# Leaving out the dummy matrix products inside the stream of a spectral filter

**Profiler page.** One profiled execution on the slowest core, in us unless ns is written; L12 is line 12 of the kernel. 1 busy time (PEld: TensorE's weight loads), 2 busy tenths in 40 slices (PEclk: granted clock), 3 DMA queues, 4 the chain that ended last, 5 costly groups with the idle time before them and its releaser, 6 DMA issues.

```text
span 1383.9 us, 32120 instructions
## 1 busy us (share of the span) xinstructions
PE 1180.1 (85%) x13876; PEld 777.1 (56%) x13876; DVE 923.2 (67%) x1525; ACT 316.4 (23%) x833; POOL 0.2 (0%) x4
## 2 busy tenths in 40 slices
PE   7888888988898888888888898888888888889865
PEld 3564655655565564655656565554654646556553
DVE  0476685667758576685667757577585776766677
ACT  2221312222131221322222132221322213232210
POOL 0000000000000000000000000000000000000000
PEclk9999999999999999999999999999999999999998
DMA  9969999999999999999999999999999999999949
GB/s 360 395 231 415 399 410 412 392 415 394 416 409 401 411 394 413 397 410 408 390 406 393 416 399 389 398 381 414 408 390 395 391 414 406 403 412 396 414 176 363
DMA packets 148699, 540.94 MB, mean 391 GB/s; under 512 B 16848, under 2 KB 17232, under 8 KB 148432
## 3 DMA queue, kind: packets, MB, share of 16 engines
q1 hardware_dynamic: 148560, 538.89, 97.9%
HBM read 270.39 MB, written 268.44 MB: 389 GB/s over the span
## 4 chain that ended last, share of the span: by engine, by line
PE 47%; DMA 25%; DVE 20%; ACT 4%; issue 3%; SPq 1%; DVEq 0%
PE ps L482 14%; DMA x_slots<-in_x 12%; DMA out<-x_slots 12%; DVE x_slots L720 9%; PE ps L421 7%; PE ps L463 5%; PE ps L583 5%; PE ps L534 4%; PE ps L445 3%; PE ps L439 3%; PE ps L543 2%; ACT image L651 2%; DVE spectrum L836 2%; PE ps L554 1%; PE ps L566 1%
## 5 line engine op out<-in xcount | busy, mean ns | idle before, releaser
L720 DVE TENSOR_TENSOR x_slots<-ps,x_slots 128x1024 f32<-128x1024 f32 x512 | 604.0, 1219 | 159.5 <-PE ps L482 159.5
L482 PE MATMUL ps<-room,w_out_sb 32*128 32x256 f32 x4096 | 296.8, 402 | 105.9 <-DVE x_slots L720 104.8
L421 PE MATMUL ps<-x_slots,w_in_sb 128*32 128x256 f32 x4096 | 288.9, 390 | 30.3 <-DMA x_slots<-in_x 28.8
L482 PEld LDWEIGHTS ps<-room,w_out_sb 32*128 32x128 f32 x4096 | 195.2, 185 | 193.5 <-issue 187.8
L612 ACT COPY projected<-ps 128x256 f32<-128x256 f32 x256 | 95.4, 372 | 423.3 <-PE ps L421 423.3
L421 PEld LDWEIGHTS ps<-x_slots,w_in_sb 128*32 128x32 f32 x4096 | 101.9, 109 | 141.1 <-DMA x_slots<-in_x 51.2
L445 PE MATMUL ps<-mats_sb 128*128 128x256 bf16 x1028 | 156.1, 279 | 4.3 <-DMA mats_sb<-in_mats 4.3
L463 PE MATMUL ps<-mats_sb,spectrum 128*128 128x128 f32 x1024 | 146.0, 286 | 4.6 <-DVE spectrum L836 4.6
L463 PEld LDWEIGHTS ps<-mats_sb,spectrum 128*128 128x128 f32 x1024 | 126.4, 194 | 32.3 <-issue 23.2
L713 DVE TENSOR_TENSOR image<-image,ps 128x128 f32<-128x128 f32 x128 | 50.5, 395 | 131.5 <-PE ps L439 131.4
L439 PE MATMUL ps<-mats_sb,projected 128*128 128x128 f32 x512 | 112.9, 303 | 20.1 <-ACT projected L612 17.6
(11 more groups left out here) (54 smaller groups left out, 547.2 us busy)
## 6 DMA issues: line engine op xcount, KB each, us to landing
x_slots<-in_x SPq DMA_DIRECT2D x512, 512.0 KB, 10.1
out<-x_slots SPq DMA_DIRECT2D x512, 512.0 KB, 9.6
bin_counts_sb<-in_bin_counts SPq DMA_DIRECT2D x1, 1150.5 KB, 16.8
mats_sb<-in_mats SPq DMA_DIRECT2D x1, 482.0 KB, 3.6
w_out_sb<-in_w_out_t SPq DMA_DIRECT2D x8, 16.0 KB, 10.1
theta_sb<-in_theta SPq DMA_DIRECT2D x1, 65.0 KB, 9.0
reach_sb<-in_reach SPq DMA_DIRECT2D x1, 65.0 KB, 11.0
w_in_sb<-in_w_in_t SPq DMA_DIRECT2D x1, 16.0 KB, 3.3
```

Source lines behind the costliest of these rows:

```text
L421: mm = nc.tensor.matmul(pj[BAND * j:BAND * j + BAND, :], w_in_sb[:, k, :], xs[:, b.slot(t), k, 2 * W * rows:2 * W * rows + 2 * W], start=( ...
L482: mm = nc.tensor.matmul(expanded[n % 3][:, bank, columns], w_out_sb[rows, e, P * k:P * k + P], y_sb[block % 4][rows, :], start=True, stop= ...
L720: nc.vector.tensor_tensor(rows, expanded[n % 3], rows, ALU.add).then_inc(added, 1)
```

**Timings so far.**

| | before |
|---|---|
| median of three runs | 1385.91 us (1383.92 to 1389.36) |
| profiled execution: its own time | 1385.72 us |
| its span | 1383.9 us |
| TensorE products busy | 1180.1 us (85%) |
| VectorE busy | 923.2 us (67%) |
| ScalarE busy | 316.4 us (23%) |
| DMA | 540.94 MB, mean 391 GB/s |
| mean granted TensorE clock | 0.984 |
| dummy products (line 445) | 1028 in all |

**Task.**

```python
x_proj = jnp.einsum('mc,bchw->bmhw', w_in, x)
fs = jnp.fft.fftshift(jnp.fft.fft2(x_proj, norm='ortho'), axes=(-2, -1))
mag_avg = jnp.abs(fs).mean(axis=1)
...   # energy by direction, two peaks, gain from them
fs_enh = fs * gain[:, None, :, :]
x_enh = jnp.fft.ifft2(jnp.fft.ifftshift(fs_enh, axes=(-2, -1)), norm='ortho').real
out = jnp.einsum('cm,bmhw->bchw', w_out, x_enh)
return x + out
```

**Patch.** All `keep_warm` calls inside `stream` behind its start are left out, together with the two waits that stood only before them. The 10 and 5 products at the start of the stream and those between the stages stay.

```diff
-WARM_BEFORE = {8: 16}
...
                     if new and ahead <= s < TILES:
-                        if old and s in WARM_BEFORE:
-                            wait_until_read(new, s)
-                            keep_warm(WARM_BEFORE[s], 6)
                         project(new, s)
-                        if old and not EXPANDS[s]:
-
-                            pe.wait_ge(added, old.at(PAIRS, PAIRS - 2))
-                            keep_warm(3)
                         if not old:
                             keep_warm(2)
                             turn_tile(new, s)
                             keep_warm(3)
-                if new and old:
-                    keep_warm(4)
```

**Predicted.** The prediction took the kernel to wait for its transfers where the change acts, with DMA busy throughout. Added clock falls cost 8 to 10 us, less up to 3 of gain, giving 1393 us, between 1382 and 1410 us.

**Effect.** Change in run time: +1.8%.

The changed kernel takes 1411.31 us in the median (1397.23 to 1418.03, four runs) against 1384.91 us for the kernel before in the runs beside it: a ratio of 1.0179, interval 1.0093 to 1.0265. It is slower, by 26 us, and its own runs spread over 21 us. The median is 1.3 us above the predicted range.

A forecast was written before the change was run, and what follows sets the result against it.

The forecast's parts named there:

- the dummies' own time is off the path: In the stream's turns, removing dummy products was to gain only 15 x 0 to 0.2 us, transfers being the wait.
- the 1.9 us at step 8: Sixteen dummy products at step 8 of each turn, the only removed time in TensorE's order; a full DMA queue swallows nearly all.
- the clock would be the cost: In the turns, mostly in the transform, TensorE's clock falling without dummies was what could cost time: 8 to 10 us.
- The price of a fall: Over eight turns of the kernel before, four clock falls cost about 4 us, 1 us each.
- the length of the added falls: Taken from the last stream, without dummies: clock at 0.66 for 5 us, a fall worth some 3.4 us at half clock.
- some ten more falls: Added clock falls expected after the change, most in the transform, on the chain of waits: 8 to 10 us.
- The term of 8 to 10 us: Cost of some ten more clock falls, most in the transform, before subtracting up to 3 us of gain.

**Why the prediction was right in its mechanism and short in its size.**

**The main cause.** The slowdown of 26 us (ratio 1.0179, interval 1.0093 to 1.0265) is TensorE's clock. With the dummy products of the stream gone, the time at half clock rose from 43 to 152 us of the span. Falls that began in the late steps of a turn or at the start of the transform had lasted 3.4 us each; now they lasted up to 17.1 us, through the last steps of the stream and into the transform. Of the dummies, the groups of three in steps 13 to 15 are enough to prevent the loss; the 16 at step 8 and the four behind the last turn can replace them in part. With the threes alone put back the kernel took 1385.24 us, a ratio of 1.0002 (0.9988 to 1.0015) to the kernel before; with the threes alone taken out of the kernel before, 1390.4 us, 1.0051 (1.003 to 1.0072).

**Where the time goes.** One turn of the changed kernel took 88.76 us, with a fall of 17.1 us; one of the kernel before, without a fall, took 83.48. Counted from the start of each turn, the last load of step 12 is used 1.0 us later (54.2 against 53.1 us). The three steps behind it take 9.1 us in place of 8.0, since TensorE needs 3.05 us for each at half clock and no longer waits for loads; the way from the last turned tile to the transform takes 0.2 us more. The transform's first products take 6.66 us in place of 3.77. That is 1.0 + 1.1 + 0.2 + 2.9 = 5.2 of the 5.3 us. The first of these terms isn't the clock, which was at full speed until 54.8 us into that turn; why this load is late is not shown. Over all 15 turns it averages out: up to the last load of step 12 a turn takes 53.6 us against 53.5, from there to the transform 10.9 against 10.1, the transform's first products 4.8 against 3.8, and the rest 16.2 in both. The late steps thus cost 10.8 us in all and the first products 14.9 (75.9 us busy against 61.0), together 25.7 of the 26.5 us between the two traced executions; turns without a fall took 82.8 to 83.0 us.

**That the dummies' own time is off the path: right, as far as it was measured.** The prediction gave 0 to 0.2 us a turn for the 1.9 us at step 8, since a full DMA queue swallows them. With only the 16 left out the kernel took 1384.23 us, ratio 0.9998 (0.9983 to 1.0012). That kernel also has more falls in the late steps, so a small gain and a small cost may hide in it together; in sum they are nothing that can be measured.

**That the clock would be the cost: right.** With all instructions and waits in place, but the dummies two columns wide, the kernel took 1404.06 us (ratio 1.0131, interval 1.0081 to 1.018). What is lost with the dummies is therefore their work. The Trainium skill, "TensorE: Matmul & The Clock Gate", section "HAM oscillation — how this bites in real kernels", describes a clock that drops at DMA waits of some 3 to 5 us between bursts of products, once in every pass of a loop. The trace agrees only in part: five of the six longest falls begin in step 12, behind a wait for its load, but that wait is of 1.2 to 1.8 us, and such falls come in some turns only.

**The price of a fall: right on average, and partly by luck.** The prediction took 1 us for each fall of 3.4 us, from 4 us that eight turns of the kernel before had lost. Here 109 us more at half clock cost 26.5 us, which is 0.24 us for each, or 0.8 us for 3.4. But no fall has this price by itself. Of the five falls that begin in those eight turns, three begin 55 to 63 us into a turn, in the late steps or across the start of the transform, in turns of 84.7 to 85.7 us, against 83.5 us for one without a fall; the other two, one of 3.4 us early in a turn and one of 6.8 us at a turn's end, are in turns of 83.3 and 83.05 us and cost nothing that shows. The 1 us is the mean of such a mixture.

**The step that failed: the length of the added falls.** The prediction reckoned with "some ten more falls", each of 3.4 us at half clock. The number came out: the 15 turns have 17 falls against 6, and seven of the 12 that began 53 to 64 us into a turn reached into the transform. The length didn't: these falls last 140 us together against 24, so 8.2 us each against 4.0, and over the whole span the added half clock is 109 us where ten falls of 3.4 us make 34. The prediction had taken its pattern from the last stream, where a fall ended by itself after 3.4 us. In the late steps of a turn the clock, once down, stayed down for 10 to 17 us in six of 15 turns; in five others the fall ended after 3.4 or 6.8 us. The term of 8 to 10 us should have been 26, which put the median 1.3 us above the range.

**What the prediction did not see: the place of a fall sets its price.** Two kernels had nearly the same time at half clock, 79 and 78 us. With the 16 at step 8 put back alone the kernel took 1399.38 us (1.0103, interval 1.0058 to 1.0148); with all late dummies put back and the 16 left out it took 1384.23 us (the traced executions: 1397.13 and 1381.42 us, both at a mean clock of 0.972). In the first most of the late falls lie in the transform, which is on the chain of waits, and its first products are busy for 72.5 us; in the second they end within the late steps, where TensorE otherwise waits for loads, and they are busy for 60.3 us.

**What each group of dummies does.** The 16 at step 8 spend TensorE's lead, so that it waits less for the load of step 12. In the two kernels that had the threes but not the 16, falls begin 51 to 58 us into the turn, about step 12, in 10 and 13 of 15 turns; in the kernel before, with both, in one. By themselves these falls cost nothing measurable if the threes end them. The four behind the last turn help the transform: with these alone put back its first products are busy for 62.5 us, and the kernel took 1396.12 us (1.0064, interval 1.0042 to 1.0086), the rest being lost in the late steps. That the lead and the wait cause the earlier start of the falls is read from the traces; delaying TensorE at step 8 without work was not tried.

The runs of the changed kernel spread over 21 us, and the time goes with the clock: 1397.23 us at a mean of 0.958, 1418.03 us at 0.940. The order of the kernels without the threes among each other is less sure than their distance from the kernel before: the intervals around 1.0103, 1.0131 and 1.0179 overlap.

**What to carry to other kernels.**

Here dummy products paid where TensorE waits for loads just ahead of a stage that is on the chain of waits: with nine of them in each turn's late steps no fall within a turn lasted over 6.8 us, all but one of the late falls ended before the transform, and the kernel took 1385.24 us in place of 1411.31. When a profile is read for the cost of the clock, the mean granted clock isn't enough; see in which stage the falls lie and how they end. And if a forecast adds falls to a stage, it needs a length for them from that stage: one seen elsewhere in the trace was too short here, and a fall can last through the stage and into the next.

**What was unexpected of the hardware.**

- A fall need not follow a long idle time. In a turn of 88.76 us of the changed kernel no wait of TensorE was over 1.73 us, and it was busy for 3.27 of the 6.40 us before the clock fell.
- At half clock TensorE showed 8.44 us busy of the next 11.10, more than before the fall, and the clock still stayed at 1.2 GHz, in this turn for 17.1 us.
- With three 256-column products more in each of steps 13 to 15, 0.82 us a group at half clock, no fall within a turn lasted over 6.8 us in the two kernels that had them without the 16 at step 8, though falls began in ten and in 13 of the 15 turns.
